# A recommendation tower on one core: Layer 3 behind all row groups of the second sub-block, y copied last, interactions rounded earlier, row numbers loaded first

## The chip, the cores and the metric

The kernel runs on one core of one Trainium2 chip. The metric is the device time of one execution in microseconds (us). The kernel before took 373.64 us, the median of 3 runs (373.41 to 374.95).

## What is computed

Each of 2048 samples has 128 dense features and 26 ids. Each id picks a row of 128 numbers from its own table, so a sample has 27 vectors of 128 numbers. The products of all pairs of these vectors go, with the dense features, through three layers:

```python
e = jnp.stack([tbl_0[ids[:, 0]], ..., tbl_25[ids[:, 25]]], axis=1)
combined = jnp.concatenate([dense[:, None, :], e], axis=1)            # (2048, 27, 128)
interactions = jnp.einsum('bfd,bgd->bfg', combined, combined)
z = jnp.concatenate([dense, interactions[:, iu, ju]], axis=1)         # upper triangle: 351 products
h = jnp.concatenate([z, dense], axis=1)                               # 607 features
h = jnp.maximum(h @ W_top1 + b_top1, 0.0)                             # 512
h = jnp.maximum(h @ W_top2 + b_top2, 0.0)                             # 256
y = h @ W_top3                                                        # 1
```

## The kernel before, in words

**Blocks.** The batch is cut into 8 blocks of 256 samples, each of two sub-blocks (j = 0 and 1) of 128. XT holds the 27 vectors of a block with the 128 dimensions on the partitions. The tables are read in two ways.

- **Rows (17 tables).** GpSimd (POOL) issues one indirect DMA per table and sub-block, 16 sub-blocks x 17 = 272 in all (L379). Each reads its row numbers from the tile `idx` in SBUF. The 17 tables form five groups of 4, 4, 4, 4 and 1 (`ROW_BANKS`). When a group's rows have landed, TensorE (PE) transposes them into a PSUM bank, one of the two `bank_x` in turn (`transpose_rows`, L403), and `rows_to_xt` copies the bank to XT, on ScalarE (ACT, L582) or, for the pairs (j, g) in `ON_DVE`, on VectorE (DVE, L728). A transpose waits until the bank's group before last has been copied.
- **Lookups (9 small tables).** DVE compares ids with row numbers (`make_onehots`, L711), and PE multiplies the one-hot tiles with the table, kept in SBUF as a high and a low part (`lookup`, L438 and L439). ACT copies each pair of tables to XT (`lookups_to_xt`, L574). The tables' parts are made once at the start: ACT rounds an item (`round_item`, L567), and DVE subtracts it from the raw item (`remainder`, L690). That DVE instruction has two inputs in SBUF.

**Products and layers.** `interactions` (L421) multiplies the 27 vectors of each sample. DVE copies the result out of PSUM (L722). SyncE (SP) writes it to DRAM (L291) and reads it back turned, in 12 transfers (L253), as `zt`. One block later ACT rounds it to `zt_high` (`round_z`, L598), DVE subtracts to make `zt_low` (`z_low`, L738, again two inputs in SBUF), and PE runs layer 1, 2 and 3 of the block before (`layer1`, `layer2`, L446 to L450; `layer3`, L496) in between the transposes. `copy_y` (L615) copies the result of layer 3 out of PSUM, and SP stores it.

**What sets the order.** Each engine's order is written out by hand in its function `steps`. PE's order in a block is: nine lookups with the five transposes of sub-block 0 between them; layer 1's first half; transpose (1, 0); layer 1's second half; interactions of sub-block 0; transpose (1, 1); layer 2; transposes (1, 2) and (1, 3); layer 3; transpose (1, 4); interactions of sub-block 1. ACT's order is that of its `steps`: the lookups of pair 3 are copied, then `round_z`, then the row groups. POOL only issues row transfers; before a sub-block's group it waits that the rows that it overwrites have been transposed. The last block's layers run apart, in `last_layers`, when both halves of its products are back.

Of the kernel before, what the change touches and what calls it, by code (L numbers as in the profile page):

```python
# [32 lines left out]
XB = len(ROW_BANKS)  # L33
# [1 line left out]
OH_BASE = 1 + N_ROWS  # L35


ON_DVE = [(1, 1), (1, 3)]
X_DVE = len(ON_DVE)
X_ACT = 2 * XB - X_DVE  # L40

# [17 lines left out]
def chunks_until(at):  # L59


    return next(c + 1 for c, end in enumerate(CHUNK_ENDS) if end >= at)
# [30 lines left out]
def build(nc, dense_t, idx_rows, ids_onehot, tables, W1d, W1p, W2, b2, W3, prods, prods_last, y):  # L93
    ctx = ExitStack()
    with ctx:
# [126 lines left out]
        def arrived(i):  # L222


            if i < len(TABLE_ITEMS):
                return stage_in[i % STAGES], 32 * (i // STAGES + 1)
            return w_in[i - len(TABLE_ITEMS)], 32
# [3 lines left out]
        def x_evacuated(n, j, g):  # L231


            upto = [(i, h) for i in range(2) for h in range(XB) if (i, h) <= (j, g)]
            if (j, g) in ON_DVE:
                return x_evac_dve, n * X_DVE + (1 + sum(u in ON_DVE for u in upto))
            return x_evac_act, n * X_ACT + (1 + sum(u not in ON_DVE for u in upto))

        def load_ids(queue, i, n):
            t0, t1 = OH_PARTS[i]  # L240
            src = ids_onehot[bass.ds(n * (N_OH * BLOCK) + t0 * BLOCK, (t1 - t0) * BLOCK)].partition_broadcast(P)
            queue.dma_start(ids_b[:, t0:t1, :].rearrange("p t b -> p (t b)"), src).then_inc(ids_ready[i], 16)
# [20 lines left out]
        def _(sp):  # L263
            def load_item(i):
                done, _ = arrived(i)
                if ITEMS[i] == W_DENSE:
                    sp.dma_start(w1_raw[:, 0, :], W1d[0]).then_inc(done, 16)
                    sp.dma_start(dense_half, W1d[1]).then_inc(done, 16)
                elif ITEMS[i] == W_PAIRS:
                    v = W1p.rearrange("t p n -> p t n")  # L270
                    sp.dma_start(w1_raw[:, 1:3, :], v[:, 0:2, :]).then_inc(done, 16)
                    sp.dma_start(w1_raw[:, 3:4, :], v[:, 2:3, :]).then_inc(done, 16)
                elif ITEMS[i] == W_2:
                    v = W2.rearrange("(t p) n -> p t n", p=P)
                    for t in range(0, 4, 2):
                        sp.dma_start(w2_raw[:, t:t + 2, :], v[:, t:t + 2, :]).then_inc(done, 16)
                else:
                    t, k0, k1 = ITEMS[i]
                    s = stage[:, i % STAGES, :]
                    v = tables[ONEHOT_FEATS[t] - 1].rearrange("(p t) d -> p (t d)", t=KTS[t])  # L280
                    here, to = slice(k0 * DIM, k1 * DIM), slice(0, (k1 - k0) * DIM)
                    sp.dma_start(s[0:112, to], v[0:112, here]).then_inc(done, 16)
                    sp.dma_start(s[112:KROWS, to], v[112:KROWS, here]).then_inc(done, 16)
# [21 lines left out]
                sp.dma_start(y[:, bass.ds(n * BLOCK, BLOCK)], y_row).then_inc(y_out, 16)  # L305

            sp.dma_start(idx[:, 0:2, :], idx_rows[:, 0:2, :]).then_inc(idx_ready[0], 16)
            load_item(0)
            load_item(1)
            load_ids(sp, 1, 0)  # L310
# [80 lines left out]
        def _(pe):  # L391
            def transpose_rows(n, j, g):

                here = 16 * len(ROW_BANKS[g])
                pe.wait_ge(rows_ready[j][g], n * here + here)
                if g > 1:
                    pe.wait_ge(*x_evacuated(n, j, g - 2))
                elif j == 1:
                    pe.wait_ge(*x_evacuated(n, 0, XB + g - 2))
                else:  # L400
                    pe.wait_ge(*x_evacuated(n - 1, 1, XB + g - 2))
                for i, at in enumerate(range(ROW_AT[g], ROW_AT[g + 1])):
                    last = nc.tensor.transpose(bank_x[(XB * j + g) % 2][:, i * SUB:(i + 1) * SUB],  # L403
                                               rows[:, j, at, :], ident[:, :])
                last.then_inc(x_done, 1)
# [124 lines left out]
            def steps(n):  # L530
                for t in range(N_OH):
                    lookup(n, t)
                    if t % 2 and t // 2 < XB:
                        transpose_rows(n, 0, t // 2)
                for g in range(N_OH // 2, XB):
                    transpose_rows(n, 0, g)
                with pe.If(n > 0):
                    layer1(n, 0)
                transpose_rows(n, 1, 0)
                with pe.If(n > 0):  # L540
                    layer1(n, 1)
                interactions(n, 0)
                transpose_rows(n, 1, 1)
                with pe.If(n > 0):
                    layer2(n)
                for g in range(2, 4):
                    transpose_rows(n, 1, g)
                with pe.If(n > 0):
                    layer3(n)
                for g in range(4, XB):  # L550
                    transpose_rows(n, 1, g)
                interactions(n, 1)

            pe.wait_ge(consts_ready, 2 + len(row_id))
# [6 lines left out]
        def _(act):  # L561
# [7 lines left out]
            def lookups_to_xt(n, g):  # L569
                t0, t1 = 2 * g, min(2 * g + 2, N_OH)  # L570
                act.wait_ge(onehot_used, n * OH_CHUNKS + chunks_until(K_AT[t1]))
                src = bank_oh[g % 2][:, 0:(t1 - t0) * BLOCK].rearrange("p (f b) -> p b f", f=t1 - t0)
                for j in range(2):
                    last = nc.scalar.copy(xt_feat[j][:, :, OH_BASE + t0:OH_BASE + t1],  # L574
                                          src[:, j * SUB:(j + 1) * SUB, :])
                last.then_inc(oh_evac, 1)

            def rows_to_xt(n, j, g):
                act.wait_ge(x_done, n * (2 * XB) + (XB * j + g + 1))
                k = len(ROW_BANKS[g])  # L580
                src = bank_x[(XB * j + g) % 2][:, 0:k * SUB].rearrange("p (f b) -> p b f", f=k)
                nc.scalar.copy(xt_feat[j][:, :, 1 + ROW_AT[g]:1 + ROW_AT[g + 1]], src).then_inc(x_evac_act, 1)  # L582
# [40 lines left out]
            def steps(n):  # L623

                act.wait_ge(gram_done, n * 4)
                dense_to_xt(n)
                for g in range(OB):
                    lookups_to_xt(n, g)
                    if g == 3:
                        round_z(n - 1)  # L630
                    if g < XB:
                        rows_to_xt(n, 0, g)
                round_h1(n - 1, 0)
                rows_to_xt(n, 1, 0)
                round_h1(n - 1, 1)
                round_dense(n)
                relu_h2(n - 1)
                rows_to_xt(n, 1, 2)
                copy_y(n - 1)
                if XB > 4:  # L640
                    rows_to_xt(n, 1, 4)

            load_ids(act, 0, 0)
            for i in range(len(TABLE_ITEMS)):
                round_item(i)
                if i == 3:
# [15 lines left out]
            rows_to_xt(0, 1, 0)  # L662
            for i in range(len(TABLE_ITEMS), len(ITEMS)):
                round_item(i)
            rows_to_xt(0, 1, 2)
            rows_to_xt(0, 1, 4)
            act.wait_ge(small_ready, 32)
            with act.Fori(1, BLOCKS) as n:
# [17 lines left out]
        def _(dve):  # L686
            def remainder(i):
                src, high, low = staged(i)
                dve.wait_ge(split_high, i + 1)
                nc.vector.tensor_tensor(low, src, high.bitcast(F32), ALU.subtract).then_inc(split_low, 1)  # L690
# [33 lines left out]
            def rows_to_xt(n, j, g):  # L724
                dve.wait_ge(x_done, n * (2 * XB) + (XB * j + g + 1))
                k = len(ROW_BANKS[g])
                src = bank_x[(XB * j + g) % 2][:, 0:k * SUB].rearrange("p (f b) -> p b f", f=k)
                nc.vector.tensor_copy(xt_feat[j][:, :, 1 + ROW_AT[g]:1 + ROW_AT[g + 1]],  # L728
                                      src).then_inc(x_evac_dve, 1)
# [31 lines left out]
            def steps(n, more):  # L761
                make_onehots(n, AHEAD, OH_ALL)
                z_low(n - 1)
                h1_remainder(n - 1)
                if more:
                    make_onehots(n + 1, 0, AHEAD // 2)
                for h in range(2):
                    g_from_psum(n, 0, h, not more)
                rows_to_xt(n, 1, 1)
                if more:  # L770
                    dense_low(n)
                    make_onehots(n + 1, AHEAD // 2, AHEAD)
                rows_to_xt(n, 1, 3)
                for h in range(2):
                    g_from_psum(n, 1, h, not more)

# [24 lines left out]
            remainder(len(TABLE_ITEMS) + 1)  # L801
            g_from_psum(0, 0, 1)
            rows_to_xt(0, 1, 1)
            remainder(len(TABLE_ITEMS) + 2)
            rows_to_xt(0, 1, 3)
            dense_low(0)
            nc.vector.memset(zt_flat, 1.0).then_inc(z_low_ready, 1)
            make_onehots(1, AHEAD // 2, AHEAD)
# [52 lines left out]
```

## Time and profile before

| | us |
|---|---|
| median of 3 runs | 373.64 |
| the profiled execution | 373.6 |
| its span, first to last instruction | 371.7 |
| busy: PE / PE weight load | 321.9 / 293.9 |
| busy: DVE / ACT / POOL | 245.5 / 106.6 / 268.7 |
| mean granted TensorE clock | 0.977 |

The span is what the trace covers; the execution's own time is 1.9 us longer. "Busy" leaves out the time between two instructions. In the rows of the timeline the first number is the start and the second the duration, both in us from the span's start; "xN" says how many instructions a row merges, and the brackets give the engine's idle time ahead of it and what ended it.

### The profile page before, as it was taken

Reading aid. Unit: us, or ns where it says so; the run is one execution under the profiler, and the core shown is the slowest. Engines: PE = TensorE matmul, PEld = TensorE weight load, DVE = VectorE, ACT = ScalarE, POOL = GpSimd, SP = SyncE. Lnnn points to the kernel's source line nnn. Section 1 sums busy time; section 2 is a strip of 40 time slices with the busy share of each in tenths; the row PEclk is TensorE's granted clock in tenths of the full one; section 3 lists DMA queues with packets and bytes.
Section 4 is the critical chain, followed back from the end, with each engine's and each line's share of the span. In section 5 each row is a group of like instructions: output and inputs, shape, how many; then the busy total and the mean of one; then the engine's idle time right before and its main releaser. Section 6 shows DMA issues by size and latency. Waiting matters only on the chain.

```text
span 371.7 us, 14692 instructions
## 1 busy us (share of the span) xinstructions
PE 321.9 (87%) x6156; PEld 293.9 (79%) x6156; DVE 245.5 (66%) x677; ACT 106.6 (29%) x228; POOL 268.7 (72%) x287
## 2 busy tenths in 40 slices
PE   0877756999899989999699988999799987999797
PEld 0866646998699978998399976998699974999686
DVE  4889867975589286957279383984579482992221
ACT  2444510242223422241222421242222421333201
POOL 5877777777777777777777777777777777777720
PEclk9989969999999999999899999999999998999999
DMA  7999724462255324351244423452244522431320
GB/s 178 272 235 283 232 53 136 106 184 60 65 165 146 107 70 145 96 177 51 64 158 105 152 71 107 122 179 65 65 152 106 160 64 57 162 79 50 100 68 12
DMA packets 32275, 45.16 MB, mean 121 GB/s; under 512 B 19157, under 2 KB 22945, under 8 KB 32262
## 3 DMA queue, kind: packets, MB, share of 16 engines
q1 hardware_dynamic: 22798, 26.85, 24.1%
q0 software_dynamic: 8960, 17.97, 18.5%
q10 hardware_dynamic: 504, 0.17, 0.3%
q8 instruction: 7, 0.11, 0.1%
q14 instruction: 6, 0.05, 0.0%
HBM read 37.88 MB, written 7.09 MB: 121 GB/s over the span
## 4 chain that ended last, share of the span: by engine, by line
PE 53%; POOL 21%; issue 11%; DMA 7%; DVE 5%; ACT 2%; SPq 0%; ACTq 0%
POOL rows L379 21%; PE bank_oh L438 14%; PE bank_oh L439 13%; PE bank_c L421 9%; PE bank_x L403 6%; DMA stage<-tbl_dram 5%; DVE onehot L711 3%; DMA rows<-tbl_dram,idx 3%; PE bank_m L446 2%; PE bank_m L447 2%; PE bank_m L450 2%; PE bank_m L496 2%; DVE tab_low L690 2%; PE bank_x L521 1%; PE bank_oh L512 1%
## 5 line engine op out<-in xcount | busy, mean ns | idle before, releaser
L379 POOL DMA_INDIRECT rows<-tbl_dram,idx x272 | 263.0, 967 | 85.3 <-issue 80.1
L711 DVE TENSOR_SCALAR onehot<-ids_b,row_id 125x256 fp32r<-125x256 int32 x576 | 180.5, 388 | 8.7 <-PE bank_oh L439 5.3
L438 PE MATMUL bank_oh<-onehot,tab_high 125*128 125x256 f32 x576 | 150.9, 299 | 18.9 <-DVE tab_low L690 9.8
L439 PE MATMUL bank_oh<-onehot,tab_low 125*128 125x256 f32 x576 | 143.9, 286 | 0.0
L438 PEld LDWEIGHTS bank_oh<-onehot,tab_high 125*128 125x128 f32 x576 | 112.2, 195 | 25.6 <-issue 13.6
L439 PEld LDWEIGHTS bank_oh<-onehot,tab_low 125*128 125x128 f32 x576 | 112.6, 195 | 0.0
L421 PE MATMUL bank_c<-XT 128*27 128x27 f32 x4096 | 54.3, 194 | 17.4 <-issue 6.5
L421 PEld LDWEIGHTS bank_c<-XT 128*27 128x27 f32 x4096 | 45.6, 104 | 27.2 <-issue 24.8
L574 ACT COPY XT<-bank_oh 128x256 f32<-128x256 f32 (+1 forms) x80 | 31.6, 482 | 98.6 <-PE bank_oh L439 98.4
L403 PE MATMUL bank_x<-ident,rows 128*128 128x128 f32 x272 | 45.4, 287 | 10.5 <-DMA rows<-tbl_dram,idx 10.5
L722 DVE COPY stage<-bank_c 128x432 f32<-128x432 f32 x32 | 19.1, 603 | 42.6 <-PE bank_c L421 39.5
L403 PEld LDWEIGHTS bank_x<-ident,rows 128*128 128x128 f32 x272 | 32.5, 145 | 16.9 <-issue 15.1
L582 ACT COPY XT<-bank_x 128x512 f32<-128x512 f32 (+1 forms) x64 | 39.6, 623 | 7.5 <-PE bank_x L403 7.5
L747 DVE SCALAR_TENSOR_TENSOR h_low<-bank_m,h_high 128x512 fp32r<-128x512 f32 x14 | 9.7, 692 | 43.8 <-ACT h_high L602 43.8
L446 PE MATMUL bank_m<-zt_high,w_high 126*128 126x256 f32 (+1 forms) x84 | 23.8, 283 | 0.0
L447 PE MATMUL bank_m<-zt_high,w_low 126*128 126x256 f32 (+1 forms) x84 | 23.8, 283 | 0.0
L450 PE MATMUL bank_m<-zt_low,w_high 126*128 126x256 f32 (+1 forms) x84 | 23.7, 283 | 0.0
L728 DVE COPY XT<-bank_x 128x512 f32<-128x512 f32 x16 | 11.0, 685 | 12.2 <-PE bank_x L403 12.2
L608 ACT ACTIVATE stage<-bank_m,b_sb 128x256 f32<-128x256 f32 x14 | 5.9, 471 | 43.7 <-PE bank_m L450 43.7
L602 ACT ACTIVATE h_high<-bank_m 128x512 fp32r<-128x512 f32 x14 | 8.4, 598 | 29.4 <-PE bank_m L450 29.4
L446 PE MATMUL bank_m<-h_high,w_high 128*128 128x256 f32 x56 | 16.2, 289 | 0.0
L450 PEld LDWEIGHTS bank_m<-zt_low,w_high 126*128 126x128 f32 (+1 forms) x84 | 16.1, 191 | 0.0
(56 smaller groups left out, 242.1 us busy)
## 6 DMA issues: line engine op xcount, KB each, us to landing
prods_dram<-stage SPq DMA_DIRECT2D x7, 864.0 KB
rows<-tbl_dram,idx POOLq DMA_INDIRECT x272, 2.7
ids_b<-ids_onehot_dram SPq DMA_DIRECT2D x8, 512.0 KB
stage<-tbl_dram SPq DMA_DIRECT2D x9, 448.0 KB
ids_b<-ids_onehot_dram SPq DMA_DIRECT2D x8, 384.0 KB
ids_b<-ids_onehot_dram SPq DMA_DIRECT2D x15, 128.0 KB, 3.2
stage<-prods_dram SPq DMA_DIRECT2D x56, 31.5 KB
xd_raw<-dense_t_dram SPq DMA_DIRECT2D x8, 128.0 KB
```

The costliest lines, as they stand in the source:

```text
L379: nc.gpsimd.indirect_dma_start(out=rows[:, j, at, :], out_offset=None, in_=tables[ROW_FEATS[at] - 1], in_offset=bass.IndirectOffsetOnAxis( ...
L403: last = nc.tensor.transpose(bank_x[(XB * j + g) % 2][:, i * SUB:(i + 1) * SUB], rows[:, j, at, :], ident[:, :])
L421: last = nc.tensor.matmul(bank_c[h][32 * s:32 * s + FEATS, q * FEATS:(q + 1) * FEATS], x, x, start=True, stop=True, tile_position=(0, 32 * s))
L438: nc.tensor.matmul(out, tab_high[0:KROWS, at, :], moving, start=(k == 0), stop=False)
L439: last = nc.tensor.matmul(out, tab_low[0:KROWS, at, :], moving, start=False, stop=(k == KTS[t] - 1))
L446: nc.tensor.matmul(out, w_h, a_h, start=first, stop=False)
L447: nc.tensor.matmul(out, w_l, a_h, start=False, stop=False)
L450: return nc.tensor.matmul(out, w_h, a_l, start=False, stop=last)
L574: last = nc.scalar.copy(xt_feat[j][:, :, OH_BASE + t0:OH_BASE + t1], src[:, j * SUB:(j + 1) * SUB, :])
L582: nc.scalar.copy(xt_feat[j][:, :, 1 + ROW_AT[g]:1 + ROW_AT[g + 1]], src).then_inc(x_evac_act, 1)
L711: nc.vector.tensor_scalar(onehot[0:KROWS, at % OH_RING, :], ids_b[0:KROWS, t, :], row_id[KTS[t]][0:KROWS, k:k + 1], None, ALU.is_equal).th ...
L722: nc.vector.tensor_copy(dst, src).then_inc(g_evac, 1)
```

## The change

Four things change.

1. On PE, layer 3 goes behind the transpose of the last row group (1, 4), directly ahead of the interactions of sub-block 1.
2. Group (1, 2) is copied by DVE and group (1, 3) by ACT, where it was the other way round. On ACT `copy_y` goes behind group (1, 4). In the first block DVE copies (1, 2) ahead of the last `remainder`.
3. On ACT `round_z` goes ahead of the copy of the fourth pair of lookups (g == 3), behind row group (0, 2).
4. The load of the first ids for the one-hots moves from ACT's queue to SP's, behind the load of the row numbers `idx` and ahead of the tables.

```diff
-ON_DVE = [(1, 1), (1, 3)]
+ON_DVE = [(1, 1), (1, 2)]
@@ SP, at the start
             sp.dma_start(idx[:, 0:2, :], idx_rows[:, 0:2, :]).then_inc(idx_ready[0], 16)
+            load_ids(sp, 0, 0)
             load_item(0)
@@ PE, steps
-                for g in range(2, 4):
+                for g in range(2, XB):
                     transpose_rows(n, 1, g)
                 with pe.If(n > 0):
                     layer3(n)
-                for g in range(4, XB):
-                    transpose_rows(n, 1, g)
                 interactions(n, 1)
@@ ACT, steps
                 for g in range(OB):
-                    lookups_to_xt(n, g)
                     if g == 3:
                         round_z(n - 1)
-                    if g < XB:
-                        rows_to_xt(n, 0, g)
+                    lookups_to_xt(n, g)
+                    rows_to_xt(n, 0, g)
...
                 relu_h2(n - 1)
-                rows_to_xt(n, 1, 2)
+                rows_to_xt(n, 1, 3)
+                rows_to_xt(n, 1, 4)
                 copy_y(n - 1)
-                if XB > 4:
-                    rows_to_xt(n, 1, 4)
-
-            load_ids(act, 0, 0)
+
@@ ACT, first block
-            rows_to_xt(0, 1, 2)
+            rows_to_xt(0, 1, 3)
             rows_to_xt(0, 1, 4)
@@ DVE, steps
                     dense_low(n)
                     make_onehots(n + 1, AHEAD // 2, AHEAD)
-                rows_to_xt(n, 1, 3)
+                rows_to_xt(n, 1, 2)
@@ DVE, first block
             rows_to_xt(0, 1, 1)
+            rows_to_xt(0, 1, 2)
             remainder(len(TABLE_ITEMS) + 2)
-            rows_to_xt(0, 1, 3)
```

## Rows read from the trace of the kernel before

**Rows 1.** The page, part 4, the chain that ended last, by engine.
```profile
PE 53%; POOL 21%; issue 11%; DMA 7%; DVE 5%; ACT 2%; SPq 0%; ACTq 0%
```
**Rows 2.** Line L379 by itself: durations min/median/max; idle before it (us, times).
```profile
L379 POOL DMA_INDIRECT rows<-tbl_dram,idx x272: 940/944/1964, 4.3 to 349.0; - x136
  issue: 80.1, 263
```
**Rows 3.** Timeline of the first 12 us: start, us, engine, line, operation.
```profile
0.75 0.41 SPq L307 DMA_DIRECT2D idx<-idx_rows_dram  x1
0.75 0.42 ACTq L242 DMA_DIRECT2D ids_b<-ids_onehot_dram  x1
4.33 1.16 POOL L379 DMA_INDIRECT rows<-tbl_dram,idx  x1 [2.76 <-DMA idx<-idx_rows_dram]
5.39 2.36 DVE L711 TENSOR_SCALAR onehot<-ids_b,row_id 125x256 fp32r<-125x256 int32 x8 [3.43 <-DMA ids_b<-ids_onehot_dram]
8.33 1.23 DVE L690 TENSOR_TENSOR tab_low<-stage,tab_high 125x1024 fp32r<-125x1024 f32 x1 [0.59 <-ACT tab_high L567]
8.41 1.96 POOL L379 DMA_INDIRECT rows<-tbl_dram,idx  x1 [0.30 <-issue]
...
10.60 1.23 DVE L690 TENSOR_TENSOR tab_low<-stage,tab_high 125x1024 fp32r<-125x1024 f32 x1 [1.04 <-ACT tab_high L567]
10.68 1.96 POOL L379 DMA_INDIRECT rows<-tbl_dram,idx  x1 [0.30 <-issue]
```
**Rows 4.** Timeline, two later table items of the first block.
```profile
14.18 1.26 DVE L690 TENSOR_TENSOR tab_low<-stage,tab_high 125x1024 fp32r<-125x1024 f32 x1
14.19 0.95 POOL L379 DMA_INDIRECT rows<-tbl_dram,idx  x1 [0.30 <-issue]
...
22.94 0.94 POOL L379 DMA_INDIRECT rows<-tbl_dram,idx  x1 [0.30 <-issue]
23.11 1.23 DVE L690 TENSOR_TENSOR tab_low<-stage,tab_high 125x1024 fp32r<-125x1024 f32 x1 [1.35 <-ACT tab_high L567]
```
**Rows 5.** Timeline, `z_low` beside POOL in block 4, and POOL in block 7.
```profile
206.32 0.96 DVE L738 TENSOR_TENSOR zt_low<-stage,zt_high 128x768 fp32r<-128x768 f32 x1 [0.32 <-ACT zt_high L598]
206.65 1.45 POOL L379 DMA_INDIRECT rows<-tbl_dram,idx  x1 [0.30 <-issue]
...
335.02 1.19 POOL L379 DMA_INDIRECT rows<-tbl_dram,idx  x1 [0.30 <-issue]
```
**Rows 6.** Timeline of block 4, the products' way back and ACT around `round_z`.
```profile
191.77 9.13 SPq L253 DMA_DIRECT2D stage<-prods_dram  x12
...
204.81 0.81 ACT L574 COPY XT<-bank_oh 128x256 f32<-128x256 f32 x2 [3.35 <-PE bank_oh L439]
205.46 0.83 ACT L598 CAST zt_high<-stage 128x768 fp32r<-128x768 f32 x1
```
**Rows 7.** Timeline of block 4's end: DVE's one-hots, PE's transposes of (1, 3).
```profile
219.36 2.59 DVE L711 TENSOR_SCALAR onehot<-ids_b,row_id 125x256 fp32r<-125x256 int32 x8
222.55 0.65 PE L403 MATMUL bank_x<-ident,rows 128*128 128x128 f32 x4 [1.42 <-DMA rows<-tbl_dram,idx]
```
**Rows 8.** Timeline of the last block's end: the last row transfers up to the interactions.
```profile
347.75 0.95 POOL L379 DMA_INDIRECT rows<-tbl_dram,idx  x1 [0.30 <-issue]
349.01 0.94 POOL L379 DMA_INDIRECT rows<-tbl_dram,idx  x1 [0.30 <-issue]
350.42 0.65 PE L403 MATMUL bank_x<-ident,rows 128*128 128x128 f32 x4 [1.28 <-DMA rows<-tbl_dram,idx]
351.01 1.02 PE L496 MATMUL bank_m<-stage,w 128*1 128x256 f32 x4
351.96 0.33 PE L403 MATMUL bank_x<-ident,rows 128*128 128x128 f32 x1
352.41 0.40 ACT L582 COPY XT<-bank_x 128x128 f32<-128x128 f32 x1
353.03 3.17 PE L421 MATMUL bank_c<-XT 128*27 128x27 f32 x256 [0.74 <-ACT XT L582]
```

## The prediction

> **What bounds the kernel now.** I read the page first: PE is busy for 87% of the span, which looks like the bound, and the chain of waits gives PE 53% and POOL 21% [rows 1]. The line of the row transfers tells otherwise [rows 2]. 272 issues have a median of 0.944 us, and 263 of the pauses ahead of them are 80.1 / 263 = 0.305 us of "issue", in which POOL waited for nothing. A free step is thus 1.249 us. From the first start at 4.33 [rows 3] to the last at 349.01 [rows 8] are 344.7 us, and 271 free steps are 338.4: all the waiting of POOL in the whole run is 6.3 us. PE catches up with it: at the end of block 4 PE is idle for 1.42 us until the rows of group (1, 3) land [rows 7], in the last block for 1.28 [rows 8]. So the time is a sum of three: when POOL starts (4.33), 272 steps with 6.3 us of waits among them, and what follows its last issue (371.7 - 349.0 = 22.7 us). An edit on PE, ACT or DVE in mid-kernel counts only through POOL's waits or through the end.
>
> **Where POOL's waits come from.** The timeline shows it, POOL beside DVE. A `z_low` runs 206.32 to 207.28; POOL's issue that starts at 206.65 takes 1.45 in place of 0.944, 0.51 more [rows 5]. The remainder of table item 0 runs 8.33 to 9.56, and the issue at 8.41 takes 1.96, 1.02 more [rows 3]. In both cases the wait begins 0.12 to 0.13 after the issue's start (207.28 - 0.51 = 206.77; 9.56 - 1.02 = 8.54) and ends with the DVE instruction. Where POOL and DVE start together, at 14.19 and 14.18, POOL takes 0.95 and waits for nothing, and DVE takes 1.26 in place of 1.23 [rows 4]. So I read: the issue needs something 0.13 after its start; a DVE instruction with two SBUF inputs that runs by then holds it up until its own end; one that has only just started doesn't. The Trainium skill (SBUF — State Buffer, "Who interferes with whom") says that a DVE instruction with two SBUF inputs contends with a GpSimd instruction that reads SBUF, whoever issues first winning. The same section infers that the building of descriptors escapes a `tensor_tensor`; by that no issue here would be longer than 0.95 beside one, and the sum would be the end's gain alone. The trace goes with the first and against the second, with 1.02 and 0.51 us.
>
> The waits known by row: items 0 and 1, 2 x 1.02 = 2.04; five of seven `z_low` (1.18, 1.45, 1.45, 1.43, 1.19 less 0.944 each; the third and the last stand in [rows 5]) 1.98; the other 2.3 lie at the first two issues and at 49 to 57 us, beside the weights' remainders.
>
> **Row numbers first (change 4).** The 128 KB of ids and the row numbers are issued at the same 0.75, on two queues [rows 3]. The row numbers take until 4.33, 3.6 us. With the ids behind them on one queue, they have the transfers to themselves. How much earlier they land, no row shows. Bounds: nothing, and 1.1 us (the ids land 5.39 - 4.33 = 1.1 later; they can't hold up more than their own share). I take half, 0.5: POOL starts at 3.8. Issue 3 then starts at 7.9 and reaches its point at 8.04, ahead of item 0's remainder (8.33): it is free. Issue 4 starts at 9.15, its point 9.28 lies in that remainder and it waits for 9.56. That is where issue 3 waited before. Issue 5 starts at about 10.7 and waits out item 1's remainder to 11.83, as issue 4 did. So behind the two remainders POOL is one whole issue ahead, 1.25 us, and this for any landing earlier by over 0.2 us; for less it gains nothing, since a wait ends when DVE ends, whenever it began. Against it: the ids' issue (0.42) now stands in SP's queue ahead of the tables, and if the tables land 0.3 later the remainders end 0.3 later. ACT's and DVE's first work moves likewise; their 0.59 and 1.04 idle [rows 3] is waiting for tables. Bounds of that shift 0 and 0.45; taken 0.3. The ids themselves may land up to 0.6 later without delay (their one-hots end at 7.75, the remainder starts at 8.33). Sum: -1.25 + 0.3 = **-0.95**; bounds -1.25 and +0.45.
>
> PE's own first block starts up to 0.45 later; in block 4 it is already the one that waits for POOL, for 1.42 [rows 7], so this is hidden.
>
> **Layer 3 behind group (1, 4), copies exchanged (changes 1 and 2).** In the last block [rows 8] the last issue but one starts at 347.75 and its rows are transposed at 350.42, 2.67 later. By the same 2.67 the single row of (1, 4), issued at 349.01, could be transposed at 351.68. It is at 351.96, since layer 3 took PE from 351.01 on: 0.28 late. Afterwards layer 3 comes behind it: transpose at 351.68, 0.15 for it, layer 3's 0.95 (351.01 to 351.96), PE free at 352.79. The copy's way takes 353.03 - 351.96 = 1.07, so 352.75. The interactions start at 352.79 in place of 353.03: **-0.25**, and all that follows (last products out, back, last layers) moves with them. Were the row's landing later than 2.67, the gain would fall to 0; were it at once, PE is the limit with layer 3 behind (1, 3): -0.4. Group (1, 3), on ACT now, is transposed by 351.07 and copied by 351.8, ahead of (1, 4). Group (1, 2) on DVE stands behind eight one-hots that end at 221.95, and (1, 4), which needs its bank, is transposed at 223.6 at the earliest: cover 1.65 less the copy's 0.69, so 1 us; without it, each block's end would move later, but PE has 1.42 idle per block. In the last block no one-hots are there. `copy_y` waits for layer 3 with nothing behind it but the next block's dense copy, which waits for the interactions (3.2 us on); SP's store is queued ahead of the write of the products, which waits longer still. Cost 0. In mid-kernel what is gained at a block's end is only longer waiting for rows.
>
> **Rounding ahead of lookups 3 (change 3).** Before the copy at 204.81 ACT is idle for 3.35 us; the cast takes 0.83 [rows 6]. SP's 12 reads are issued by 200.9. With the 2.67 of a row transfer they have landed by 203.6, the cast ends by 204.4, 0.4 ahead of the lookups: hidden. If not hidden it delays the pair's copy by at most its 0.83, and PE needs that bank a block later. DVE then doesn't wait the 0.32 [rows 5] ahead of `z_low`. PE isn't waiting for it, so by itself 0.
>
> **What moves the phases.** But `z_low` starts 0.32 earlier plus what the block before ended earlier (about 0.25, as worked out for the last), 0.57 together, and its place beside POOL's steps of 1.25 sets the waits. An issue in whose way it is by chance waits between 0 and 0.83 (0.96 - 0.13), and about 2 in 3 are hit: 0.3 to 0.37 on the mean, seven times 2.1 to 2.6, where it is 1.98 now. In block 4, 0.57 earlier turns the wait of 0.51 into none, but 0.3 more would bring `z_low` upon the issue before, for up to 0.83. Bounds: -2.0 (none hit) and +3.8 (seven times 0.83 less 1.98). I take 0, near what chance gives.
>
> **Sum.** The profiled execution took 373.6, as the median of the runs (373.64). 373.6 - 0.95 - 0.25 = **372.4**; I state 372.5, for the mean of the phases is slightly above what it is now.
>
> **Rivals.**
> - *The gain at the start is swallowed* (chance 0.25). The remainder at 23.11 starts 0.04 after POOL's point (22.94 + 0.13) [rows 4]. Let POOL be 0.05 later against it and it waits 1.2: -0.95 + 1.2 - 0.25 = 0.0, 373.6. Also if the row numbers land less than 0.2 earlier: 373.6 - 0.25 = 373.35 or, with tables 0.3 late, 373.65. For it: the start is full of such remainders. Against: tables and POOL's waits move together. I price it at 373.5.
> - *The port comes free* (0.15). `z_low`, earlier, starts within 0.1 of POOL's issue or ends ahead of its point, and the same phase recurs, as 0.33 does now in three blocks. Two thirds or all of 1.98 goes: 372.4 - 1.3 to 2.0 = 370.4 to 371.1.
> - *Slower, the port is hit each block* (0.13). The same recurrence, the other way: `z_low` starts 0.1 to 0.4 ahead of an issue's point in each block, 0.55 to 0.83 each, 3.9 to 5.8 in seven in place of 1.98: 372.4 + 1.9 to 3.8 = 374.3 to 376.2. It decides from an average wait over 0.45 us per `z_low`; above that it eats the 1.2 gained.
> - *The forecast*, 371.6 to 373.2, has 0.47.
>
> **How the numbers follow.** Under 0.5% (1.9 us) a measurement of this kernel hardly tells from no change. Faster by more needs under 371.8: most of the second rival and an edge of the forecast, 0.14 + 0.08 = 0.22. Slower needs over 375.5: half of the third rival and little else, 0.08. The rest, 0.70, is within. The range is 371.0 to 374.9: it leaves out the best half of the second rival and the worst half of the third.
>
> **What would show it.** Right: POOL's first issue starts at 3.5 to 4.1; issue 3 takes 0.94 and issues 4 and 5 wait; POOL's last issue starts about 1 us earlier than 349.01; the interactions of the last block start 3.78 us behind POOL's last issue (4.02 before); `z_low` follows the one-hots without idle. Wrong: the first issue still at 4.3 (the ids were no hindrance); POOL idle for transposes; the 22.7 us behind the last issue longer; (1, 4) waiting for DVE's copy of (1, 2); a `z_low` that waits for the products' reads, with the lookups behind it.

## The result, and where the time went

The changed kernel takes 371.07 us, the median of 7 runs (369.85 to 371.36), the one before 373.64. The ratio is 0.9907, interval 0.9878 to 0.9936: 3.5 us faster by the ratio, 2.6 by the medians, whose quotient, 0.9931, lies within the interval. The profiled execution took 371.36 us, its span is 369.3.

The prediction's sum still holds term by term: POOL's first issue, 271 steps of 1.249 us, POOL's waits, and what follows its last issue. The line of the row transfers in the changed kernel (columns as in [rows 2]) has the same median step:

```profile
L380 POOL DMA_INDIRECT rows<-tbl_dram,idx x272: 940/944/1972, 2.7 to 346.5; - x136
  issue: 80.8, 265
```

The table is worked out from the timelines of POOL. "Waits" is what issues of over 0.97 us took above 0.945, by number of the issue: 0 to 29 are the first 45 us, 30 to 49 the stretch up to 70 us with the weights' remainders, the rest are the blocks. "Behind" is the span less the last issue's start.

| profiled kernel | first issue | waits 0-29 | 30-49 | 50-271 | last issue | behind |
|---|---|---|---|---|---|---|
| before | 4.33 | 2.36 | 1.68 | 2.17 | 349.01 | 22.7 |
| changed | 2.71 | 2.65 | 1.51 | 1.13 | 346.45 | 22.9 |
| difference | -1.62 | +0.29 | -0.17 | -1.04 | -2.56 | +0.2 |

The table compares one execution of each kernel; how far such a row repeats is seen in the rows of the experiments.

So POOL starts 1.6 us earlier, waits 1.0 us less in the blocks, and the end gives nothing. The start in the changed kernel's timeline (answers to [rows 3]):

```profile
0.75 0.41 SPq L307 DMA_DIRECT2D idx<-idx_rows_dram  x1
1.21 0.42 SPq L242 DMA_DIRECT2D ids_b<-ids_onehot_dram  x1
2.71 1.16 POOL L380 DMA_INDIRECT rows<-tbl_dram,idx  x1 [1.14 <-DMA idx<-idx_rows_dram]
...
8.05 1.04 ACT L566 CAST tab_high<-stage 125x1024 fp32r<-125x1024 f32 x1 [6.02 <-DMA stage<-tbl_dram]
...
9.13 1.23 DVE L686 TENSOR_TENSOR tab_low<-stage,tab_high 125x1024 fp32r<-125x1024 f32 x1 [0.58 <-ACT tab_high L566]
9.20 1.97 POOL L380 DMA_INDIRECT rows<-tbl_dram,idx  x1 [0.30 <-issue]
...
11.31 1.23 DVE L686 TENSOR_TENSOR tab_low<-stage,tab_high 125x1024 fp32r<-125x1024 f32 x1 [0.96 <-ACT tab_high L566]
11.47 1.88 POOL L380 DMA_INDIRECT rows<-tbl_dram,idx  x1 [0.31 <-issue]
```

The row numbers are there at 2.71. The two remainders run 0.8 and 0.7 later than before, and again each holds up one issue, now the sixth and the seventh instead of the fourth and the fifth. In the blocks (answers to [rows 5] and [rows 6]):

```profile
164.30 0.94 DVE L734 TENSOR_TENSOR zt_low<-stage,zt_high 128x768 fp32r<-128x768 f32 x1
165.03 1.03 POOL L380 DMA_INDIRECT rows<-tbl_dram,idx  x1 [0.30 <-issue]
...
201.58 0.83 ACT L597 CAST zt_high<-stage 128x768 fp32r<-128x768 f32 x1 [1.08 <-DMA stage<-prods_dram]
203.96 0.82 ACT L573 COPY XT<-bank_oh 128x256 f32<-128x256 f32 x2 [1.54 <-PE bank_oh L440]
...
205.08 1.00 DVE L734 TENSOR_TENSOR zt_low<-stage,zt_high 128x768 fp32r<-128x768 f32 x1
205.09 0.94 POOL L380 DMA_INDIRECT rows<-tbl_dram,idx  x1 [0.30 <-issue]
```

The rounding waits 1.08 for the products, ends at 202.4, and ACT is idle for another 1.54 before the lookups: hidden. `z_low` has no idle ahead of it. It starts 0.73 ahead of an issue three times, which costs 0.09 each, together with one twice and 1.0 ahead of one once, which costs nothing; the seventh, in block 1, starts 0.27 ahead and costs 0.55. The seven take 0.82 of waits, where they took 1.98.

One thing that the prediction listed as a sign of being wrong did appear: in blocks 1 to 4 the transpose of (1, 4) waits for DVE's copy of (1, 2), 0.5 to 0.9 us each. In block 4:

```profile
221.80 0.33 PE L404 MATMUL bank_x<-ident,rows 128*128 128x128 f32 x1 [0.94 <-DVE XT L724]
```

It cost nothing: no pause between two of POOL's issues is longer than 0.31 us in the whole profile, so none waited for PE.

### The profile page after: what moved, and what is told of

It reads as the page before. It is cut to its first block, busy times and chain, and to the rows that moved or that the text cites. A ratio compares the mean times of both kernels' runs of the same rounds, so it can differ in the third digit from the quotient of the medians.

```text
span 369.3 us, 14692 instructions
## 1 busy us (share of the span) xinstructions
PE 324.7 (88%) x6156; PEld 298.8 (81%) x6156; DVE 244.0 (66%) x677; ACT 108.4 (29%) x228; POOL 267.7 (72%) x287
## 4 chain that ended last, share of the span: by engine, by line
PE 67%; DVE 11%; issue 8%; DMA 7%; POOL 4%; ACT 1%; SPq 0%; DVEq 0%; ACTq 0%
PE bank_oh L439 18%; PE bank_oh L440 16%; PE bank_c L422 13%; DVE onehot L707 7%; PE bank_x L404 6%; DMA stage<-tbl_dram 5%; POOL rows L380 4%; PE bank_m L447 3%; PE bank_m L448 3%; PE bank_m L451 3%; PE bank_m L497 2%; DMA rows<-tbl_dram,idx 2%; DVE tab_low L686 2%; PE bank_x L522 1%; DVE XT L724 1%
## 5 line engine op out<-in xcount | busy, mean ns | idle before, releaser
L439 PEld LDWEIGHTS bank_oh<-onehot,tab_high 125*128 125x128 f32 x576 | 113.5, 197 | 27.2 <-issue 14.5
L440 PEld LDWEIGHTS bank_oh<-onehot,tab_low 125*128 125x128 f32 x576 | 114.1, 198 | 0.0
L422 PE MATMUL bank_c<-XT 128*27 128x27 f32 x4096 | 58.7, 199 | 12.0 <-issue 5.5
L422 PEld LDWEIGHTS bank_c<-XT 128*27 128x27 f32 x4096 | 49.3, 109 | 23.4 <-issue 20.1
L448 PEld LDWEIGHTS bank_m<-zt_high,w_low 126*128 126x128 f32 (+1 forms) x84 | 16.1, 191 | 0.0
```

The source lines that it names most:

```text
L422: last = nc.tensor.matmul(bank_c[h][32 * s:32 * s + FEATS, q * FEATS:(q + 1) * FEATS], x, x, start=True, stop=True, tile_position=(0, 32 * s))
L439: nc.tensor.matmul(out, tab_high[0:KROWS, at, :], moving, start=(k == 0), stop=False)
L440: last = nc.tensor.matmul(out, tab_low[0:KROWS, at, :], moving, start=False, stop=(k == KTS[t] - 1))
L448: nc.tensor.matmul(out, w_l, a_h, start=False, stop=False)
```

## Experiments

Ratios are to the kernel before, run on the same chip. Two theories stand against each other throughout: that the time is POOL's start plus its waits beside DVE, and that PE's and ACT's order gives the gain.

**Each change alone.** e1 has change 4 alone, e2 change 3, e3 changes 1 and 2; e4 is the changed kernel without change 4:

```diff
 e4: first ids back on ACT's queue
-            load_ids(sp, 0, 0)
+            load_ids(act, 0, 0)      # ahead of ACT's first round_item
```

> The kernel before with change 4 alone (the first ids behind the row numbers on SP's queue). My theory, that POOL's start and its waits for DVE's two-input instructions set the time: POOL starts at 2.7 us as in the changed kernel (4.33 before), two table remainders still hold it up by about 1 us each, and z_low's waits are a draw of 0 to 5; the time is 1.6 us less, with 0.6 either way for the phases: 371.4 to 372.6. Rival, that the gain comes from the order on PE and ACT and the start is swallowed by a longer wait behind the later tables: within 0.4 us of 373.64.

> The kernel before with change 3 alone (interactions rounded ahead of the fourth pair of lookups). My theory: POOL starts at 4.33, the first 60 us are as before, z_low follows the one-hots without the 0.32 us of idle, so that the waits of 0.51 beside z_low become about 0.2 and those of 0.24 go: POOL ends 1.0 to 1.3 us earlier, 372.3 to 372.7, if the phases stay otherwise. Rival, that DVE's 0.32 us don't reach POOL: 373.6.

> The kernel before with changes 1 and 2 alone (layer 3 behind all transposes, copies of groups 2 and 3 exchanged, y copied last). My theory: the stretch from POOL's last issue to the last block's interactions shrinks from 4.02 to 3.8 us at full TensorE clock; the rest is a draw of the phases: 372.9 to 374.0. Rival, that this edit is the main gain (PE freed for each block's end): 371.5 to 372.3.

> The changed kernel without change 4 (the first ids again on ACT's queue at the same moment as the row numbers). My theory: POOL starts at 4.33 again and the time rises from 371.07 by about 1.6 us, 372.1 to 373.2. Rival, that change 4 is swallowed by POOL's waits for table remainders: 371.0 to 371.4.

| kernel | ratio (interval) | first issue | waits 0-29 | 30-49 | 50-271 | behind |
|---|---|---|---|---|---|---|
| e1 change 4 | 0.9984 (0.9960 to 1.0007) | 2.76 | 2.35 | 2.37 | 2.37 | 23.7 |
| e2 change 3 | 0.9946 (0.9922 to 0.9969) | 4.78 | 1.29 | 1.73 | 1.53 | 22.7 |
| e3 changes 1, 2 | 0.9971 (0.9947 to 0.9995) | 4.43 | 0.49 | 1.20 | 2.78 | 23.0 |
| e4 all but 4 | 0.9942 (0.9920 to 0.9964) | 4.48 | 0.46 | 2.53 | 0.99 | 22.7 |

By the ratios change 3 is the largest part, 2.0 us, though its interval overlaps that of changes 1 and 2. Its median, 372.39, lay within my 372.3 to 372.7, in part by luck: in its profile the waits in the blocks fell by 0.64 and not by 1.0 to 1.3, and those of the first 30 issues, which were to stay, by 1.07.

With change 4 POOL's first issue comes 1.5 to 2.1 us earlier in every profile, but alone it gives only 0.6 us, and the interval reaches from a gain of 1.5 to a loss of 0.3: my expectation, a gain of 1.0 to 2.2 us, was missed by the ratio, though not excluded. In e1's profile the earlier start is lost again by 0.7 us more of waits at issues 30 to 49 and by 1.0 us behind the last issue, at a lower clock.

How much a start is worth shows in POOL's start plus the waits of the first 30 issues. With the ids issued beside the row numbers it is 4.9 to 6.7 (before 6.7, e2 6.1, e3 and e4 4.9, e6 5.0, e7 6.5), with change 4 it is 5.1 to 5.4 (changed, e1, e8, e10). So the late start is often made up for by lower waits, and change 4 gains about 0.4 us there on the mean. e4 was to take 372.1 to 373.2 and took 371.76, 0.7 above the changed kernel by the medians and 1.3 by the ratios, between the two forecasts.

e3 gave 1.1 us, between its two forecasts (up to 0.7, and 1.3 to 2.1). Its last interactions start 3.68 us behind POOL's last issue, where 3.8 was expected and it was 4.02, but they end no sooner (7.16 against 7.19), and its waits in the blocks rose, so in its one profile the gain is that of the first waits. Whether they are lower in most of its runs stays open. The three ratios multiply to 0.990, what all changes together gave.

**Does DVE hold POOL up?** e7 replaces `z_low` in the kernel before by a DVE instruction with one SBUF input; e9 does so for every remainder in the changed kernel.

```diff
 e7: z_low (the low part is left out)
-                nc.vector.tensor_tensor(zt_low[:, :, :], zt[:, :, :], zt_high[:, :, :].bitcast(F32),
-                                        ALU.subtract).then_inc(z_low_ready, 1)
+                nc.vector.tensor_scalar(zt_low[:, :, :].rearrange("p t b -> p (t b)"), zt_flat.bitcast(I32),
+                                        row_id[KTS[0]][:, 0:1], None, ALU.is_equal).then_inc(z_low_ready, 1)
 e9: the same form in remainder(), z_low() and dense_low(), in the changed kernel
```

> The kernel before with z_low made by a DVE instruction of the same size with one SBUF input (a compare of zt with a constant; the low part of the products is thus left out). My theory, that two SBUF inputs of DVE hold up POOL's issues: no issue beside z_low takes over 1.0 us, the waits behind 60 us fall from 2.2 to about 0.2, and the time falls by 2.0 us (ratio 0.9947), like change 3 alone. Rival, that the waits come from the phase or from something else at that moment (ACT's cast, SP's ids load): they stay at 2 us, ratio 1.00.

> The changed kernel with every remainder on DVE (tables, weights, z_low, dense_low) made by an instruction of the same size with one SBUF input; the low parts are thus left out. My theory: all of POOL's waits for them go, 2.65 up to 30 us, most of 1.5 at 50 to 58, and 0.8 beside z_low, so that POOL's last issue starts at 2.7 + 338.4 + 0.5 to 1.3, 341.6 to 342.4, and the time is 4 us under the changed kernel's 371.07: 366.5 to 367.5. Rival, that PE is the bound once POOL is freed: POOL's issues then wait for transposes or rows lie ready, and the time falls by under 2 us.

e7: ratio 0.9952 (0.9928 to 0.9977), waits in the blocks 1.23. e9: 368.71 us, ratio 0.9868 (0.9831 to 0.9904), waits 1.18, 0.82 and 0.46, the last issue at 343.76. Time and waits fell. e9 is 1.5 us under the changed kernel by the ratios, 2.4 by the medians, and the rival had named under 2; what speaks against it is the trace: no pause between POOL's issues is over 0.32 us, PE waits for rows eight times, 7.4 us in all, and POOL's last issue comes 2.7 us earlier, where its waits fell by 2.8. PE did not become the bound. But my numbers were too good in both (0.2 us of waits in e7, 366.5 to 367.5 us for e9), for a large compare with one input isn't free either; that e7's time came as forecast (0.9947) is luck in part, since its waits in the blocks fell by 0.9 and not by 2.0. The timeline of e7, then of e9:

```profile
123.90 0.62 DVE L738 TENSOR_SCALAR zt_low<-stage,row_id 128x768 fp32r<-128x768 int32 x1 [0.33 <-ACT zt_high L598]
124.23 1.11 POOL L379 DMA_INDIRECT rows<-tbl_dram,idx  x1 [0.31 <-issue]
```

```profile
48.23 1.65 DVE L686 TENSOR_SCALAR w_low<-w_raw,row_id 128x512 fp32r<-128x512 int32 x2
49.01 1.69 POOL L380 DMA_INDIRECT rows<-tbl_dram,idx  x1 [0.30 <-issue]
```

The 768 elements take 0.62 us, where the two-input form took 0.96, and the issue at 124.23 waits 0.17, again until the instruction's end (124.23 + 0.12 + 0.17 = 124.52). In e9 the second of the two merged instructions, 1536 wide and 1.00 us long, starts 0.13 ahead of the issue, which waits 0.74. The Trainium skill (VectorE: DVE Perf Modes, "Mode 2×_2P — use both read ports for one tensor") says that a single-input instruction out of SBUF can use both read ports for its one tensor; the shorter time agrees, and so does a wait beside it, if the issue needs one of these ports; no run here shows the ports themselves. The small one-hots (125x256), which run in half of the span, lengthen an issue by at most 0.14, and only a few times a run.

So two inputs in SBUF are not needed for a wait. What the operands' place does is seen in all fourteen profiles, without an edit. A DVE instruction with two SBUF inputs that starts 0.04 us or more ahead of an issue and runs on past its first 0.15 held it up 131 times of 131, each time until the instruction's end, to within 0.01. One that reads PSUM did so in none of 299 cases, though `h_low` has a second input in SBUF. The timeline of the kernel before:

```profile
253.10 0.69 DVE L747 SCALAR_TENSOR_TENSOR h_low<-bank_m,h_high 128x512 fp32r<-128x512 f32 x1 [3.63 <-ACT h_high L602]
253.36 0.94 POOL L379 DMA_INDIRECT rows<-tbl_dram,idx  x1 [0.30 <-issue]
```

The issue starts 0.26 behind `h_low` and takes its 0.94; held up to `h_low`'s end it would have taken 0.31 more. Beside a `z_low` in that place (0.27 ahead, in the early-rounding kernels) an issue takes 0.55 more.

**Is it the place in time?** e8 holds `z_low` back in the changed kernel by one more DVE instruction; e6 runs it twice in the kernel before.

```diff
 e8, in z_low(), behind its wait (e6: the subtraction itself, into a tile that nothing reads)
+                nc.vector.tensor_scalar(dump[:, :], xd_raw[:, :].bitcast(I32), row_id[KTS[0]][:, 0:1], None,
+                                        ALU.is_equal)
                 nc.vector.tensor_tensor(zt_low[:, :, :], zt[:, :, :], zt_high[:, :, :].bitcast(F32),
```

> The changed kernel with one more DVE instruction (a compare of 128x256, about 0.35 us, one SBUF input, its result unused) ahead of z_low, so that z_low starts as late as before the change though ACT's order is the new one. Theory that the 0.32 us of z_low's start are what change 3 brings: three of seven z_low come to lie 0.35 us ahead of an issue, with waits of 0.5 each; POOL's waits behind 60 us rise from 1.1 to 1.6 or more, the time by 0.5 to 1.0 us. Rival, that ACT's order itself brings it (row group (0, 3) copied earlier): as the changed kernel.

> The kernel before with z_low's DVE instruction run twice in a row (the first into a tile that nothing reads), 0.96 us more of DVE per block, for which DVE has time. Theory: of two instructions in a row, 1.92 us, at least one always lies over an issue; POOL's waits behind 60 us rise from 2.2 to between 3.5 and 6 us, and the time by as much, +1.3 to +3.8 us (ratio 1.0035 to 1.010). Rival, that DVE's two-input instructions are not what holds POOL up: waits unchanged, ratio 1.000.

e8: 372.04 us, ratio 0.9953 (0.9926 to 0.9981) where the changed kernel has 0.9907. The waits in the blocks are 2.17 again, three of 0.55 among them. Its timeline in block 4:

```profile
204.66 0.55 DVE L735 TENSOR_SCALAR dump<-xd_raw,row_id 128x256 fp32r<-128x256 int32 x1
205.12 0.94 DVE L737 TENSOR_TENSOR zt_low<-stage,zt_high 128x768 fp32r<-128x768 f32 x1
205.39 1.49 POOL L381 DMA_INDIRECT rows<-tbl_dram,idx  x1 [0.30 <-issue]
```

So it is the start of `z_low` against POOL's steps that change 3 improves, and not ACT's new order: 2.17 is outside of what the kernels with early rounding and unchanged `z_low` have, 0.67 to 1.53. The time rose by 1.0 us by the medians and 1.7 by the ratios, where 0.5 to 1.0 was expected. Part of e8's ratio lies at its end (behind: 23.5) and in its first waits. e6 missed what I expected: ratio 0.9977 (0.9954 to 1.0000), waits in the blocks 2.00, not 3.5 to 6. Its timeline says why:

```profile
207.92 0.96 DVE L739 TENSOR_TENSOR dump<-stage,zt_high 128x768 fp32r<-128x768 f32 x1 [0.32 <-ACT zt_high L599]
208.51 1.18 POOL L380 DMA_INDIRECT rows<-tbl_dram,idx  x1 [0.30 <-issue]
208.80 0.95 DVE L741 TENSOR_TENSOR zt_low<-stage,zt_high 128x768 fp32r<-128x768 f32 x1
210.00 0.95 POOL L380 DMA_INDIRECT rows<-tbl_dram,idx  x1 [0.30 <-issue]
```

The issue waits for the first instruction only, 0.24, and gets in ahead of the second; its next one comes 1.25 later, when the second (0.95) is over. A wait thus depends on one instruction's place, not on how much DVE does in all.

These places are few. With late rounding (before, e1, e3, e12) `z_low` starts 0.31 to 0.34 us ahead of an issue, 0.58 to 0.60 ahead, or 0.15 behind its start, in 26 of 28 cases, which costs 0.5, 0.24 and nothing. With early rounding (changed, e2, e4, e5, e10, e11) it starts 0.27, 0.73, 0.01 or 1.0 ahead, in 42 of 42, which costs 0.55, 0.09 and nothing; the dear place is taken 5 times. So the seven `z_low` together cost 1.9 to 2.5 us late and 0.3 to 1.4 early. Why just these places, no run shows.

**A better version.** In e5 and e11 (the same kernel, on two chips) ACT issues the first ids when the row numbers have landed; e12 has this edit alone, in the kernel before. e10 is the changed kernel again, beside e11, e12 and e6.

```diff
 e5, e11 against the changed kernel
-            load_ids(sp, 0, 0)
+            act.wait_ge(idx_ready[0], 16)
+            load_ids(act, 0, 0)      # ahead of ACT's first round_item
```

> The changed kernel, but the first ids go out on ACT's queue once the row numbers have landed, so that neither the row numbers share the transfers with them nor SP issues the tables later. My theory: POOL starts at 2.7 us as in the changed kernel, table item 0 is rounded at 7.3 to 7.6 (8.05 changed, 7.26 before), and POOL's start plus its waits up to 30 us is between 4.5 and 5.4: 0 to 0.8 us faster than the changed kernel, ratio to before 0.989 to 0.991. Rival, that one issue in two is lost at any start, since a wait ends with DVE and not earlier: as the changed kernel, 0.991.

> The changed kernel once more, on the chip of the three next to it, to compare them side by side: ratio to before 0.991 as on the first chip, if the gain doesn't hang on the chip.

> The changed kernel with the first ids on ACT's queue behind the landing of the row numbers, once more beside the changed kernel. Theory (start plus waits of the first 30 us is 3.6 in place of 5.4 us): ratio 0.987 to 0.989, 1 to 1.8 us under the changed kernel. Rival, that the low waits of its one profile were luck: within 0.5 us of the changed kernel.

> The kernel before with that one edit alone: ACT waits for the row numbers to land, then issues the first ids. Theory: POOL starts at 2.8 us in place of 4.4 and the tables aren't issued later, so start plus waits of the first 30 us falls below 5 us; ratio 0.993 to 0.996, more than change 4 alone gave (0.998). Rival, that an earlier start is swallowed whatever its form: 0.998 to 1.000.

| kernel | us | ratio (interval) | first issue | waits 0-29 | 30-49 | 50-271 | behind |
|---|---|---|---|---|---|---|---|
| e5 | 369.24 | 0.9886 (0.9845 to 0.9926) | 2.86 | 0.76 | 1.49 | 0.67 | 22.7 |
| e11 | 370.11 | 0.9889 (0.9858 to 0.9921) | 2.75 | 1.48 | 1.49 | 0.67 | 22.8 |
| e10 changed | 371.33 | 0.9916 (0.9884 to 0.9949) | 2.87 | 2.42 | 2.49 | 1.22 | 22.9 |
| e12 | 371.72 | 0.9920 (0.9891 to 0.9948) | 2.89 | 0.77 | 2.41 | 2.02 | 22.7 |

By the medians e11 is 1.2 us under the changed kernel beside it; the intervals of the two ratios overlap, so "faster" rests on e5 and e11 agreeing, on two chips, and on the waits. e5 and e12 gained more than I had expected (ratios of 0.989 to 0.991, and 0.993 to 0.996): start plus first waits is 3.6 to 4.2 in e5, e11 and e12, where change 4 has 5.1 to 5.4. The reason is not quite the one expected, that the tables are issued no later: the first table item is there for its rounding at 5.5 to 5.9, ahead even of the kernel before (7.26) and of my 7.3 to 7.6. The timeline of e5:

```profile
2.59 0.39 ACTq L242 DMA_DIRECT2D ids_b<-ids_onehot_dram  x1
2.86 1.16 POOL L379 DMA_INDIRECT rows<-tbl_dram,idx  x1 [1.28 <-DMA idx<-idx_rows_dram]
...
9.59 2.58 DVE L708 TENSOR_SCALAR onehot<-ids_b,row_id 125x256 fp32r<-125x256 int32 x8 [7.63 <-DMA ids_b<-ids_onehot_dram]
12.09 2.35 DVE L687 TENSOR_TENSOR tab_low<-stage,tab_high 125x1024 fp32r<-125x1024 f32 x2
13.09 1.03 POOL L379 DMA_INDIRECT rows<-tbl_dram,idx  x1 [0.30 <-issue]
```

The ids now land behind the tables, at 9.6 in place of 5.4 [rows 3]. DVE starts late, and the first two remainders run one behind the other instead of 2.3 apart; beside them POOL waits 0.09 here (1.02 in e11), where it waited 2.04 before. That first work of DVE and PE starts later costs nothing.

## Why the prediction was off

- *POOL's steps as the bound*: right. In all profiles the median issue is 0.944 and POOL's last issue sets the rest; freeing POOL in e9 freed the time.
- *The wait that ends with DVE's instruction*: right in kind and size beside every instruction with two SBUF inputs; e7, e8 and e9 move the waits as it says. Its edge was read wrongly: the instruction must have started ahead of the issue, not only ahead of the point 0.12 behind the issue's start. In 113 cases in which it started between 0.04 ahead and 0.12 behind, the issue did not wait for it. In e2:

```profile
23.55 0.94 POOL L379 DMA_INDIRECT rows<-tbl_dram,idx  x1 [0.30 <-issue]
23.66 1.23 DVE L690 TENSOR_TENSOR tab_low<-stage,tab_high 125x1024 fp32r<-125x1024 f32 x1 [1.30 <-ACT tab_high L567]
```

  So the example of the rival "swallowed", POOL 0.05 later at 22.94 and a wait of 1.2, would have cost nothing; POOL would have to be 0.21 later.
- *Row numbers first*: the term -0.95 was put together wrongly. I bounded the earlier landing by 1.1, as the ids' own share; it was 1.62, and in the other profiles the early starts (2.75 to 2.89) stand 1.4 to 2.0 ahead of the late ones (4.33 to 4.78). The tables came 0.8 later, over my bound of 0.45. The gain in the profile is -1.62 + 0.29 = -1.33, 0.4 from my term, for both errors nearly cancel. That this is a draw and no fixed gain shows in e1 (0.6 us, not clear of nothing) and in e3's and e4's low waits: the rival "swallowed" was half true for this edit.
- *Phases of `z_low`*: the step that failed most. I took 0 for a term that measured -1.04. I had worked out that 0.57 earlier turns the repeated 0.51 into none, then took the mean of chance instead. But the places of `z_low` repeat (0.33 ahead in three blocks before, 0.73 or 0.01 in five changed), so the mean of chance was no estimate of it. It was also added up too high: two in three hit, for 0 to 0.83, is 0.28 on the mean and 1.9 in seven, not 2.1 to 2.6. All kernels with the early rounding and unchanged `z_low` have waits of 0.67 to 1.53 in the blocks (changed, e2, e4, e5, e10, e11), those with the late rounding 2.02 to 2.78 (before, e1, e3, e12). The rival "the port comes free" had this mechanism, at 0.15; a bit over half of the 1.98 went, and the measured 371.07 is at the upper end of its 370.4 to 371.1.
- *Layer 3 behind (1, 4)*: -0.25 expected, +0.2 measured. The end of the changed kernel, then of e4, which has the same order:

```profile
346.45 0.94 POOL L380 DMA_INDIRECT rows<-tbl_dram,idx  x1 [0.30 <-PE bank_x L404]
...
347.81 0.65 PE L404 MATMUL bank_x<-ident,rows 128*128 128x128 f32 x4 [1.61 <-DMA rows<-tbl_dram,idx]
...
349.04 0.35 PE L404 MATMUL bank_x<-ident,rows 128*128 128x128 f32 x1 [0.58 <-DMA rows<-tbl_dram,idx]
349.32 1.44 PE L497 MATMUL bank_m<-stage,w 128*1 128x256 f32 x3
...
350.98 2.85 PE L422 MATMUL bank_c<-XT 128*27 128x27 f32 x250
```

```profile
346.84 0.94 POOL L379 DMA_INDIRECT rows<-tbl_dram,idx  x1 [0.30 <-issue]
...
349.59 0.32 PE L403 MATMUL bank_x<-ident,rows 128*128 128x128 f32 x1 [0.61 <-DMA rows<-tbl_dram,idx]
349.85 1.02 PE L496 MATMUL bank_m<-stage,w 128*1 128x256 f32 x4
350.59 3.48 PE L421 MATMUL bank_c<-XT 128*27 128x27 f32 x256
```

In e4 the interactions end 7.23 behind the last issue (350.59 + 3.48 - 346.84), before 7.19 [rows 8]. The row came 0.2 earlier through its transpose, as worked out (2.75 against 2.95). But layer 3 starts 0.26 behind that transpose and not 0.15, takes 1.02 and not 0.95, and the interactions' first records overlap it without the end coming sooner. The sign that I had named, a start 3.78 behind the last issue (3.75 in e4), thus came true without the gain that it was to show. Three terms of about 0.1 that I rounded down ate a gain of 0.25. In the changed kernel's profile a lower clock comes on top. Its windows, one microsecond each:

```profile
348.00:349.00 1.00, 0.46 (x4) 0.22 (x3) 0.00 (x0) 0.50 (x1) 1.00 (x3) 1.00 0.44 106
350.00:351.00 1.00, 1.00 (x13) 0.37 (x12) 0.00 (x0) 0.00 (x0) 0.00 (x0) 0.50 0.27 46
```

The third column from the right is the granted clock, 1.00 (2.4 GHz) and then 0.50 (1.2 GHz); ahead of the fall PE had been idle for 1.61 us up to 347.81. Layer 3 takes 1.9 us there (349.32 to 351.18) against 1.0 in e4. This is not the new order's doing alone: behind the last issue the mean granted clock is 0.86 to 0.93 in the profiles of the changed kernel, e1, e2, e5 and e8 to e11, and 1.00 in those of the kernel before, e3, e4, e6, e7 and e12, and e1 and e2 have the old order on PE, e3 and e4 the new one.
- *The rest*: the rounding stayed hidden, though it waits for the products (1.08 in block 4), PE never stood in POOL's way, and `copy_y` delayed nothing that the profile shows. The cover of 1 us for DVE's copy of (1, 2) was not there in blocks 1 to 4, but cost nothing.

The forecast of 372.5 was 1.4 us too high: by the profile 1.0 from the phases, 0.4 from the start and 0.2 from the waits at 50 to 58 us, against 0.4 that the end didn't give; what remains is the spread between one profile and the medians. By the ratio the gain is 3.5 us, where 1.1 was forecast; of that the two profiles show 2.4, and where the rest lies is open. The step that failed is the same: `z_low`'s phases, put at 0.

## What to carry to other kernels

Where one engine's issue rate sets the time, write the time as its first start, its steps, its waits and what follows its last step, and ask of every edit on another engine only which of these it moves. Where an instruction of a neighbour can hold such an issue up, its place within the step repeats from block to block: work the place out block by block, for moving it by 0.3 us (e2, ratio 0.9946) gave as much as replacing it by a shorter instruction with one input (e7, 0.9952). A gain at a start that ends in such a wait is a draw: count it together with the first of these waits.

## What was not expected of the hardware

- A memset on DVE holds up an issue, though it has no SBUF input and starts 0.08 after it. The timeline of e1:

```profile
57.50 0.41 DVE L733 TENSOR_TENSOR xd_low<-xd_raw,xd_high 128x256 fp32r<-128x256 f32 x1
57.95 1.73 POOL L380 DMA_INDIRECT rows<-tbl_dram,idx  x1 [0.30 <-issue]
58.03 0.70 DVE L807 MEMSET stage<- 128x768 f32 x1
```

  The issue takes 0.79 more, as long as from its start to the memset's end. The same 0.80 stands in the profiles of the kernel before, e2, e6 and e12. The memset is made once, so it costs 0.8 us in those, and 0.04 in the changed kernel, where it runs almost wholly under an issue that the last remainder holds up anyway.
- An issue and a two-input instruction that start within 0.02 us of each other don't cost the issue anything, and DVE only 0.03 to 0.05: not the whole length of the other. The same instruction 0.04 ahead of the issue costs it all that is left (0.51 beside a `w_low` of 0.68 us in the changed kernel).
- The row numbers' small load (128 x 136 bytes) lands 1.4 to 2.1 us sooner, by POOL's first start, when the 128 KB of ids are not issued at the same moment on another queue. Whether the sharing of the transfers or the second queue costs it was not separated.
